# Gather stages of a graph network kernel: GpSimd waits for VectorE before the third and the fifth gather of a group

## The chip, the cores and the metric

The kernel runs on one core of a Trainium2 chip. The metric is the device time of one launch in microseconds (us), the median of several runs. A profile of one more execution gives the trace: TensorE (PE; its weight loads are PEld), VectorE (DVE), ScalarE (ACT), GpSimd (POOL) and SyncE (SP), which issues most of the plain transfers.

## The reference

3125 nodes with 256 features, 53125 edges sorted by target. Two layers follow each other, each a graph step and a feed-forward step with experts. The change touches the two graph steps:

```python
# first graph step: attention over the edges (8 heads of 32)
Q, K, V = (n @ Wq), (n @ Wk), (n @ Wv)             # n = layernorm(x)
score = (Q[src] * K[tgt]).sum(-1) * scale + edge_attr @ We
attn  = segment_softmax(score, tgt)
x = x + segment_sum(attn * V[tgt], tgt) @ Wo + bo
x = x + ffn0(layernorm(x))                         # top-1 of 8 experts
# second graph step: messages from source nodes
f   = layernorm(x)
msg = (f[src] @ W1 + (f[src] * f[tgt]) @ W2) / scale(src, tgt)
agg = segment_sum(msg, tgt)
x = x + normalise(leaky_relu(f @ W1 + agg + b))
x = x + ffn1(layernorm(x))                         # top-2 of 8 experts
```

## The kernel before

The kernel is written as a row of blocks with hand-made orders: each engine has its own list of instructions, and semaphores hold them together. The edges stand as 128 partitions of 420 successive edges (J = 420). Both gather stages go over the 420 columns in NK = 84 groups of G = 5.

**First gather stage** (block of lines 704 to 1021). For column u of group n GpSimd issues an indirect DMA that fetches the 128 rows of Q of the sources into `qr[:, n % GQ, u]`, a ring of GQ = 8 groups (line 810). TensorE expands the K rows of the targets with one-hot matrices into `psK`, in three banks of two, two and one columns (line 908). VectorE makes part of the one-hots for the next group (lines 980, 1006, 1008), waits for the five gathers of group n, multiplies `qr` by the three banks one after another (line 1013; each raises `s_kfree`, which started at 3) and reduces the whole group over the heads' 32 elements (line 1016; raises `s_free`). Before group n with n >= 8 GpSimd waits for `s_free >= n - 7`, that is, for the reduction of group n - 8.

**Second gather stage** (block from line 2283). `pair_rows` holds the normalised rows `f`. For each column, VectorE keeps a running sum along the partition, `sum = previous * same + row` (line 2379), where `same` is 0 at the first edge of a target. Each sum depends on the one before, so each raises VectorE's own semaphore `dve_order` and the next waits for it (`link`). Behind the first sum of a group VectorE raises `s_acc` (line 2382), by which ScalarE may copy out the group before (line 2461) and SyncE store it; behind the fifth it raises `s_free7` (line 2383). The rows come in one of two ways:

- by a gather of GpSimd into `fr[:, n % GI, u]`, a ring of GI = 4 groups (line 2321); before group n with n >= 4 GpSimd waits for `s_free7 >= n - 3`, that is, for the fifth sum of group n - 4;
- for the fifth column of 48 of the groups (those in `PG`) by TensorE: VectorE makes a one-hot matrix of the sources (line 2367), TensorE multiplies it with three bf16 parts of `f` in 75 matmuls (line 2341), and ScalarE copies the result into `fr`. A short matmul (line 2332) hands the sources of the next such column to VectorE; TensorE issues it in the midst of the 75.

At the beginning of this block VectorE and ScalarE split `f` into the three parts, in 15 pieces (VectorE's lines 2355 and 2362), with the first two groups of sums between them. Later groups of sums also carry the moments of the next layer norm (lines 2406, 2407) or its application (line 2414) for one tile of nodes each.

A semaphore increment that stands alone (`v.sem_inc`) is an instruction of its own in the engine's list. A wait rides on the instruction behind it, where that has no other one; else it is an instruction of its own too.

Of the kernel before, what the change touches and what calls it, by code (L numbers as in the profile page):

```python
# [18 lines left out]
G = 5  # L19
# [7 lines left out]
GI = 4  # L27
GQ = 8
# [26 lines left out]
class Order:  # L55
# [5 lines left out]
    def link(self, eng, ins):  # L61
        ins.then_inc(self.sem, 1)
        self.n += 1
        eng.wait_ge(self.sem, self.base + self.n)
# [9 lines left out]
def build(nc, x, src, dst, edge_attr_64, L0_gnn_Wq, L0_gnn_Wk, L0_gnn_Wv, L0_gnn_We, L0_gnn_Wo, L0_gnn_bo,  # L74
# [13 lines left out]
    def sem(name):  # L88
        return top.enter_context(nc.semaphore(name))
# [7 lines left out]
    with top:  # L97
# [62 lines left out]
        def inverse_root(v, y, a, t):  # L160


            link = lambda ins: dve_order.link(v, ins)
            link(nc.vector.tensor_scalar(y.bitcast(I32), a.bitcast(I32), 1, None, ALU.logical_shift_right))
            link(nc.vector.tensor_scalar(y.bitcast(I32), y.bitcast(I32), -1.0, float(0x5F3759DF), ALU.mult, ALU.add))
            for _ in range(3):
                link(nc.vector.tensor_tensor(t, y, y, ALU.mult))
                link(nc.vector.scalar_tensor_tensor(t, t, -0.5, a, ALU.mult, ALU.mult))
                link(nc.vector.scalar_tensor_tensor(y, t, 1.5, y, ALU.add, ALU.mult))
# [61 lines left out]
        def sem1(name):  # L231
            sems1.append(nc.alloc_semaphore(name=name))
            return sems1[-1]
# [4 lines left out]
        with ExitStack() as st:  # L238
# [463 lines left out]
        s_kt, s_kabs, s_kta, s_kx, s_kfree, s_dT, s_dk, s_dst1 = (sem1(n) for n in (  # L702
            "k_onehots", "k_distances", "k_onehots_act", "k_expanded", "k_banks_free", "dots_turned", "dots_kept", "dots_stored"))
        with ExitStack() as st:
# [99 lines left out]
            @block.gpsimd  # L804
            def _(pool):
                for n in range(AHEAD, NK):
                    if n >= GQ:
                        pool.wait_ge(s_free, n - GQ + 1)
                    for u in range(G):
                        nc.gpsimd.indirect_dma_start(out=qr[:, n % GQ, u, :], out_offset=None, in_=q_rows,  # L810
                                                     in_offset=bass.IndirectOffsetOnAxis(ap=src_t[:, n, u:u + 1], axis=0))\
                          .then_inc(s_got[n % GQ], 16)

                for s in sems0:
                    pool.sem_clear(s)
# [1460 lines left out]
        NORMS = MOMENTS + T + 1  # L2276
        PIECES = [(i, u, min(u + 2, G)) for i in range(NG) for u in range(0, G, 2)]
        s_chunk = [sem(f"f_chunk{n}_loaded") for n in range(AT)]
        s_hi7, s_rest7, s_mid7, s_lo7 = (sem(n) for n in ("f_high", "f_rest", "f_middle", "f_low"))
        s_cols7, s_colb, s_named7 = sem("sources_float"), sem("sources_wide"), sem("sources_on_all")  # L2280
        s_oh7, s_pe7, s_pek7 = sem("onehots7_made"), sem("rows7_by_pe"), sem("rows7_by_pe_kept")
        carry_row = sb(top, "carry_row", [E, D])
        with ExitStack() as st:
# [15 lines left out]
            def sums(n, u):  # L2299

                return psA[:, n % 2, u * D:(u + 1) * D]

            def by_pe(n, u):

                return u == G - 1 and n in PG

            def piece(m):

                i, a, b = PIECES[m]
                return (chunk[:, i % AT, a:b, :].rearrange("p u d -> p (u d)"), psP[0:P, m % 2, 0:(b - a) * D],  # L2310
                        [f_part[:, c, i * G + a:i * G + b, :].rearrange("p u d -> p (u d)") for c in range(3)])

            @block.gpsimd
            def _(pool):
                for n in range(NK):
                    if n >= GI:
                        pool.wait_ge(s_free7, n - GI + 1)
                    for u in range(G):
                        if by_pe(n, u):
                            continue  # L2320
                        nc.gpsimd.indirect_dma_start(out=fr[:, n % GI, u, :], out_offset=None, in_=f_rows,  # L2321
                                                     in_offset=bass.IndirectOffsetOnAxis(ap=f_at[:, n * G + u:n * G + u + 1], axis=0))\
                          .then_inc(s_got7[n % GI], 16)
# [23 lines left out]
            @block.vector  # L2347
            def _(v):
                link = lambda ins: dve_order.link(v, ins)

                def rest(m):

                    _, whole, part = piece(m)
                    v.wait_ge(s_hi7, m + 1)
                    link(nc.vector.tensor_tensor(whole, whole, part[0], ALU.subtract))
                    v.sem_inc(s_rest7, 1)

                def low_part(m):

                    _, whole, part = piece(m)  # L2360
                    v.wait_ge(s_mid7, m + 1)
                    nc.vector.tensor_tensor(part[2], whole, part[1], ALU.subtract).then_inc(s_lo7, 1)

                def one_hots(k):

                    v.wait_ge(s_named7, k + 1)
                    nc.vector.tensor_tensor(onehot[:, k % 2], psP[0:P, k % 2, D:D + E].unsqueeze(1).to_broadcast([P, T, E]),  # L2367
                                            node_f[:].unsqueeze(2).to_broadcast([P, T, E]), ALU.is_equal).then_inc(s_oh7, 1)

                def add(n):  # L2370

                    v.wait_ge(s_got7[n % GI], sum(16 for m in range(n % GI, n + 1, GI) for u in range(G) if not by_pe(m, u)))
                    if n >= 2:
                        v.wait_ge(s_kept7, n - 1)
                    for u in range(G):
                        prev = sums(n, u - 1) if u else sums(n + 1, G - 1)
                        if by_pe(n, u):
                            v.wait_ge(s_pek7, PG.index(n) + 1)
                        link(nc.vector.scalar_tensor_tensor(sums(n, u), prev, same[:, n * G + u:n * G + u + 1],  # L2379
                                                            fr[:, n % GI, u, :], ALU.mult, ALU.add))  # L2380
                        if u == 0:
                            v.sem_inc(s_acc, 1)  # L2382
                    v.sem_inc(s_free7, 1)

                nc.vector.tensor_copy(cols7[:], src_i[:, G - 1::G]).then_inc(s_cols7, 1)
                link(nc.vector.tensor_tensor(rsq_deg[:], rsq_deg[:], has_in[:], ALU.mult))
                link(nc.vector.memset(sums(1, G - 1), 0.0))
                n = 0
                for m in range(len(PIECES)):
                    rest(m)  # L2390
                    if m:
                        low_part(m - 1)
                    if m % 5 == 4 and m < 10:
                        add(n)
                        n += 1
                low_part(len(PIECES) - 1)
                for n in range(n, NK):
                    if n + 2 in PG:
                        one_hots(PG.index(n + 2))
                    add(n)  # L2400
                    if MOMENTS <= n < MOMENTS + T:
                        t = n - MOMENTS
                        if t % G == 0:
                            v.wait_ge(s_sum[t // G], 32)
                            v.sem_inc(carrier, 1)
                        link(nc.vector.bn_stats(stats6[:], x_sb[:, t, :]))
                        link(nc.vector.bn_aggr(mv6[:, t, :], stats6[:]))
                    if n == MOMENTS + T:
                        link(nc.vector.tensor_scalar(var6, mv6[:, :, 1], LN_EPS, None, ALU.add))
                        inverse_root(v, inv_dev6[:], var6, root_t[:, 0:T])  # L2410
                        link(nc.vector.tensor_tensor(inv_dev6[:], inv_dev6[:], has_in[:], ALU.mult))
                    if NORMS <= n < NORMS + T:
                        t = n - NORMS
                        nc.vector.tensor_scalar(n_sb[:, t, :], x_sb[:, t, :], mv6[:, t, 0:1], inv_dev6[:, t:t + 1],
                                                ALU.subtract, ALU.mult)
                v.sem_inc(s_acc, 1)

            @block.scalar
            def _(act):
# [10 lines left out]
                def middle_part(m):  # L2430

                    _, whole, part = piece(m)
                    act.wait_ge(s_rest7, m + 1)
                    nc.scalar.activation(part[1], whole, ACT.Copy).then_inc(s_mid7, 1)
# [477 lines left out]
```

## Time and profile before

| | us |
|---|---|
| median of three runs | 2183.23 (2180.49 to 2189.46) |
| the profiled execution, its own time | 2188.38 |
| its span, first to last instruction | 2186.7 |
| TensorE busy | 1793.6 (82%) |
| VectorE busy | 1298.2 (59%) |
| GpSimd busy | 1153.1 (53%) |
| ScalarE busy | 926.6 (42%) |

Busy shares are means over stages that differ, so they tell little about one stage. In the rows below a line names the source line, the engine, the operation and out<-in by the tiles' names. "idle before" is the time in which that engine did nothing just ahead of these instructions, and "<-" names what ended it: "issue" means that nothing the profile shows was waited for, and a "q" behind an engine's name means its sequencer. Register, semaphore and branch instructions are not counted as busy.

### The profile page before, as it was taken

How to read it: one execution, taken by the hardware profiler on the slowest of the kernel's cores; microseconds unless marked ns; L12 is line 12 of the kernel's file. 1: busy time of each engine (PE TensorE's matmuls, PEld its weight loads, DVE VectorE, ACT ScalarE, POOL GpSimd, SP SyncE). 2: the span in 40 equal slices, each digit the busy share in tenths (PEclk: the TensorE clock that was granted, in tenths of full speed). 3: DMA queues.
4: the chain of work that ended last, by engine and by line, in shares of the span. 5: the costliest groups of instructions: out<-in, count | busy, mean ns of one | idle time of the engine just before them, and what ended most of it. 6: DMA issues, size and time to landing. Idle time of an engine off the chain costs nothing. (4 is left out here: it accounts for less than half of the span.)

```text
span 2186.7 us, 40874 instructions
## 1 busy us (share of the span) xinstructions
PE 1793.6 (82%) x12824; PEld 1515.7 (69%) x12825; DVE 1298.2 (59%) x2717; ACT 926.6 (42%) x1836; POOL 1153.1 (53%) x1158
## 2 busy tenths in 40 slices
PE   5727887888776799789709999999778699999996
PEld 4615766666555677566408888788767699999995
DVE  7326986777768643436568899899748622222221
ACT  4515765555543344446452222222235534343341
POOL 2667777777770400036567777677540044454452
PEclk9957987787878799889959999999988699999998
DMA  3588665555566164457577866666641567777775
GB/s 94 128 179 199 170 163 154 152 156 153 154 163 138 39 179 118 147 149 224 171 199 253 263 219 218 200 231 221 230 143 36 181 204 194 199 191 193 198 192 145
DMA packets 201875, 379.40 MB, mean 174 GB/s; under 512 B 43573, under 2 KB 137706, under 8 KB 201551
## 3 DMA queue, kind: packets, MB, share of 16 engines
q1 hardware_dynamic: 136743, 223.25, 33.9%
q0 software_dynamic: 64176, 152.51, 26.6%
q10 hardware_dynamic: 840, 2.16, 0.3%
q8 instruction: 64, 1.05, 0.2%
q14 instruction: 52, 0.43, 0.1%
HBM read 273.60 MB, written 107.64 MB: 174 GB/s over the span
## 5 line engine op out<-in xcount | busy, mean ns | idle before, releaser
L810 POOL DMA_INDIRECT qr<-q_rows,src_t x415 | 406.0, 978 | 128.7 <-issue 123.8
L2341 PE MATMUL psP<-f_part,onehot 125*128 125x256 bf16 x3600 | 409.2, 275 | 26.3 <-DVE onehot L2367 26.2
L2321 POOL DMA_INDIRECT fr<-pair_rows,dst_i x372 | 355.0, 954 | 125.3 <-issue 110.0
L2341 PEld LDWEIGHTS psP<-f_part,onehot 125*128 125x128 bf16 x3600 | 353.5, 99 | 73.5 <-DVE onehot L2367 30.6
L908 PE MATMUL psK<-kp,oh_k 126*128 x1680 | 278.1, 327 | 98.4 <-DVE qr L1013 67.9
L908 PEld LDWEIGHTS psK<-kp,oh_k 126*128 126x128 bf16 x1680 | 189.0, 114 | 169.8 <-issue 103.8
L1922 ACT ACTIVATE m1hT<-m1psH,m1par 128x128 f32<-128x128 f32 x448 | 127.7, 368 | 251.0 <-PE m1psH L1942 251.0
L2379 DVE SCALAR_TENSOR_TENSOR psA<-psA,same,fr 128x256 f32<-128x256 f32 x420 | 206.4, 491 | 35.7 <-DVE psA L2379 15.6
L1942 PEld LDWEIGHTS m1psH<-m1xT,n_rows 128*128 128x128 f32 x1792 | 208.7, 192 | 3.7 <-DVE m1xT L2005 0.9
L1942 PE MATMUL m1psH<-m1xT,n_rows 128*128 128x128 f32 x1792 | 209.1, 275 | 0.7 <-DVE m1xT L2005 0.7
L1965 PE MATMUL m1psY<-w_all,m1hT 128*128 x896 | 203.7, 380 | 0.0
L1013 DVE TENSOR_TENSOR qr<-qr,psK 128x512 f32<-128x512 f32 (+1 forms) x252 | 136.1, 592 | 105.1 <-DMA qr<-q_rows,src_t 102.4
L1887 POOL DMA_INDIRECT sum<-m1yr,to_i x56 | 90.9, 1622 | 188.6 <-DVE m1yr L2027 185.7
L1965 PEld LDWEIGHTS m1psY<-w_all,m1hT 128*128 128x128 f32 x896 | 165.9, 190 | 21.4
L2461 ACT ACTIVATE acc<-psA 128x1280 f32<-128x1280 f32 x84 | 103.8, 1236 | 174.6 <-DVEq L2382 163.3
L2367 DVE TENSOR_TENSOR onehot<-psP,node_f 125x3200 bf16<-125x3200 f32 x48 | 167.5, 3489 | 7.4 <-PE psP L2332 5.2
L831 ACT ACTIVATE dist<-loc,k_neg 126x640 bf16<-126x640 bf16 x170 | 130.8, 820 | 65.3 <-DMA loc<-locals_ 39.1
L1016 DVE TENSOR_REDUCE dots<-qr 128x40 f32<-128x1280 f32 x84 | 125.0, 1488 | 2.9
L2023 DVE TENSOR_TENSOR m1yr<-m1psY,m1b 128x256 f32<-128x256 f32 x56 | 23.8, 424 | 163.0 <-PE m1psY L1965 163.0
L835 ACT ACTIVATE oh_k<-dist,ones 126x1280 bf16<-126x1280 bf16 x85 | 115.8, 1362 | 10.1
L2206 PE MATMUL m0psY<-w_first,m0hT 128*64 x448 | 104.1, 387 | 2.5 <-ACT n_rows L2182 2.3
L2209 PE MATMUL m0psY<-n_rows,m0hT 128*64 128x256 f32 x448 | 104.2, 387 | 0.0
(506 smaller groups left out, 2834.8 us busy)
## 6 DMA issues: line engine op xcount, KB each, us to landing
n_rows<-in_L_ffn_W_dram SPq DMA_DIRECT2D x56, 1024.0 KB
run_rows<-acc SPq DMA_DIRECT2D x84, 640.0 KB
loc<-locals_ SPq DMA_DIRECT2D x85, 157.5 KB
ea<-in_edge_attr_dram SPq DMA_DIRECT2D x84, 140.0 KB
w_first<-in_L_ffn_Wd_dram SPq DMA_DIRECT2D x8, 1024.0 KB, 11.6
w_all<-in_L_ffn_W_dram SPq DMA_DIRECT2D x8, 1024.0 KB, 10.0
m1b<-in_L_ffn_b_dram SPq DMA_DIRECT2D x56, 128.0 KB, 2.9
qr<-q_rows,src_t POOLq DMA_INDIRECT x420
```

What stands on the lines that cost most here:

```text
L810: nc.gpsimd.indirect_dma_start(out=qr[:, n % GQ, u, :], out_offset=None, in_=q_rows, in_offset=bass.IndirectOffsetOnAxis(ap=src_t[:, n, u: ...
L831: last = nc.scalar.activation(dist[:, c - CD, :], loc[:, slot, :], ACT.Abs, bias=k_neg[:, c:c + 1])
L908: last = nc.tensor.matmul(psK[:, m, (u - a) * D:(u - a + 1) * D], oh_k[:, K_SLOT[g], c, u * E:(u + 1) * E], kp[:, bass.ds(first[u] + c, 1) ...
L1013: nc.vector.tensor_tensor(row[:, a:b].rearrange("p u d -> p (u d)"), row[:, a:b].rearrange("p u d -> p (u d)"), psK[:, m, 0:(b - a) * D], ...
L1016: nc.vector.tensor_reduce(dots[:, :, at].rearrange("p h u -> p u h"), row.rearrange("p u (h d) -> p u h d", h=H), AX.X, ALU.add).then_inc( ...
L1922: last = nc.scalar.activation(hT[s][:, m, :], psH[s][:, m * 128:(m + 1) * 128], ACT.Gelu, bias=par[s][:, m:m + 1] if own_w1 else b1_0[:, m ...
L1942: last = nc.tensor.matmul(psH[s][:, m * 128:(m + 1) * 128], w1[s if own_w1 else 0][:, k, m * 128:(m + 1) * 128], xT[s][:, k, :], start=(k ...
L1965: last = nc.tensor.matmul(psY[:, s, 0:D], hT[s][:, m, :], w, start=(m == 0), stop=(m == KC - 1))
L2321: nc.gpsimd.indirect_dma_start(out=fr[:, n % GI, u, :], out_offset=None, in_=f_rows, in_offset=bass.IndirectOffsetOnAxis(ap=f_at[:, n * G ...
L2341: last = nc.tensor.matmul(psP[:, k % 2, 0:D], onehot[:, k % 2, t, :], f_part[:, c, t, :], start=(t == 0 and c == 0), stop=(t == T - 1 and ...
L2367: nc.vector.tensor_tensor(onehot[:, k % 2], psP[0:P, k % 2, D:D + E].unsqueeze(1).to_broadcast([P, T, E]), node_f[:].unsqueeze(2).to_broad ...
L2379: link(nc.vector.scalar_tensor_tensor(sums(n, u), prev, same[:, n * G + u:n * G + u + 1], fr[:, n % GI, u, :], ALU.mult, ALU.add))
```

## The change

Both gather loops of GpSimd get two more waits. In the first stage, before the third and the fifth gather of group n, GpSimd waits for the first and the second product of group n - 7, by the count that these raise already. In the second stage it waits for the first and the third sum of group n - 3, and since no semaphore counts single sums, VectorE raises a new one, `s_sum7`, behind each of the 420 sums. Where a fifth row comes from TensorE, the fifth wait falls away with the gather.

```diff
                     if n >= GQ:
                         pool.wait_ge(s_free, n - GQ + 1)
                     for u in range(G):
+                        if n >= GQ and u in (2, 4):
+                            pool.wait_ge(s_kfree, (n - GQ + 1) * 3 + 3 + u // 2)
                         nc.gpsimd.indirect_dma_start(out=qr[:, n % GQ, u, :], out_offset=None, in_=q_rows,
...
+        s_sum7 = sem("columns7_summed")
...
                     for u in range(G):
                         if by_pe(n, u):
                             continue
+                        if n >= GI and u in (2, 4):
+                            pool.wait_ge(s_sum7, (n - GI + 1) * G + u - 1)
                         nc.gpsimd.indirect_dma_start(out=fr[:, n % GI, u, :], out_offset=None, in_=f_rows,
...
                         link(nc.vector.scalar_tensor_tensor(sums(n, u), prev, same[:, n * G + u:n * G + u + 1],
                                                             fr[:, n % GI, u, :], ALU.mult, ALU.add))
+                        v.sem_inc(s_sum7, 1)
                         if u == 0:
                             v.sem_inc(s_acc, 1)
                     v.sem_inc(s_free7, 1)
```

## Rows read from the trace of the kernel before

**Rows 1.** Costliest groups of the page: busy, mean ns of one | idle before.
```profile
L810 POOL DMA_INDIRECT qr<-q_rows,src_t x415 | 406.0, 978 | 128.7 <-issue 123.8
...
L2321 POOL DMA_INDIRECT fr<-pair_rows,dst_i x372 | 355.0, 954 | 125.3 <-issue 110.0
...
L2379 DVE SCALAR_TENSOR_TENSOR psA<-psA,same,fr 128x256 f32<-128x256 f32 x420 | 206.4, 491 | 35.7 <-DVE psA L2379 15.6
...
L1013 DVE TENSOR_TENSOR qr<-qr,psK 128x512 f32<-128x512 f32 (+1 forms) x252 | 136.1, 592 | 105.1 <-DMA qr<-q_rows,src_t 102.4
...
L2367 DVE TENSOR_TENSOR onehot<-psP,node_f 125x3200 bf16<-125x3200 f32 x48 | 167.5, 3489 | 7.4 <-PE psP L2332 5.2
```

**Rows 2.** Line 810: what ended GpSimd's idle time (us, times).
```profile
  issue: 123.8, 406
  DVE dots L1016: 4.9, 9
```

**Rows 3.** Timeline of GpSimd, first stage: start, us, instruction [idle before].
```profile
184.77 0.95 POOL L810 DMA_INDIRECT qr<-q_rows,src_t  x1 [0.30 <-issue]
...
190.80 0.95 POOL L810 DMA_INDIRECT qr<-q_rows,src_t  x1 [2.45 <-DVE dots L1016]
```

**Rows 4.** Busy time in one stretch: PE, PEld, DVE, ACT, POOL, clock, DMA.
```profile
1133.00:1577.00 444.00, 412.62 (x3696) 364.38 (x3695) 391.68 (x546) 126.56 (x176) 326.35 (x342) 0.97 0.71 231
```

**Rows 5.** TensorE's waits, 1140 to 1577 us.
```profile
PE psP L2341 <- DVE onehot L2367: 26.2, 13, 12.0
```

**Rows 6.** VectorE's waits for others, 1133 to 1577 us (total, times, longest).
```profile
DVE psA L2379 <- DMA fr<-pair_rows,dst_i: 7.1, 5, 2.3
DVE onehot L2367 <- PE psP L2332: 5.2, 9, 2.0
...
DVE psA L2379 <- ACT fr L2457: 1.9, 1, 1.9
DVE psA L2379 <- ACT acc L2461: 1.7, 3, 0.6
```

**Rows 7.** Line 2321, 1140 to 1577 us: GpSimd's wait for slots, landing times.
```profile
  DVEq L2383: 8.1, 9
...
DMA to landing us min/median/max: 2.7/3.5/6.9
```

**Rows 8.** Timeline of ScalarE at the second stage's end.
```profile
1576.74 1.24 ACT L2461 ACTIVATE acc<-psA 128x1280 f32<-128x1280 f32 x1 [1.10 <-DVEq L2416]
```

**Rows 9.** Timeline of VectorE, first stage, at the first full ring.
```profile
187.40 1.61 DVE L1013 TENSOR_TENSOR qr<-qr,psK 128x512 f32<-128x512 f32 x3
...
192.14 0.69 DVE L1013 TENSOR_TENSOR qr<-qr,psK 128x512 f32<-128x512 f32 x1
```

**Rows 10.** Timeline of VectorE, second stage: two groups of sums.
```profile
1135.95 0.49 DVE L2379 SCALAR_TENSOR_TENSOR psA<-psA,same,fr 128x256 f32<-128x256 f32 x1 [0.23 <-DVE psA L2379]
1136.60 2.08 DVE L2379 SCALAR_TENSOR_TENSOR psA<-psA,same,fr 128x256 f32<-128x256 f32 x4 [0.15 <-DVE psA L2379]
1138.90 0.49 DVE L2379 SCALAR_TENSOR_TENSOR psA<-psA,same,fr 128x256 f32<-128x256 f32 x1 [0.23 <-DVE psA L2379]
```

**Rows 11.** Timeline of VectorE: moments behind a group of sums, twice.
```profile
1309.04 0.43 DVE L2406 BATCH_NORM_STATS2 stats<-x_sb 125x6 f32<-125x256 f32 x1 [0.27 <-DVE psA L2379]
...
1316.00 0.43 DVE L2406 BATCH_NORM_STATS2 stats<-x_sb 125x6 f32<-125x256 f32 x1 [0.15 <-DVE psA L2379]
```

**Rows 12.** VectorE's groups of instructions, 1090 to 1577 us: the pieces.
```profile
L2355 DVE TENSOR_TENSOR psP<-psP,f_part 125x512 f32<-125x512 f32 (+1 forms) x15 | 9.2, 611 | 12.6 <-ACT psP L2428 12.3
```

**Rows 13.** Timeline of TensorE around its longest idle time.
```profile
1386.94 2.47 PE L2341 MATMUL psP<-f_part,onehot 125*128 125x256 bf16 x21 [0.47 <-DVE onehot L2367]
...
1399.71 4.66 PE L2341 MATMUL psP<-f_part,onehot 125*128 125x256 bf16 x21 [4.18 <-DVE onehot L2367]
1404.16 0.63 PE L2332 MATMUL psP<-ident,col_wide 128*125 128x128 f32 x2
1404.59 8.61 PE L2341 MATMUL psP<-f_part,onehot 125*128 125x256 bf16 x75
```

## Prediction

> **What bounds the kernel now.** I read the list of costliest groups first, because it shows which lines the change sits on. Lines 810 and 2321 are the two GpSimd gathers, 415 and 372 of them [rows 1]. In the first stage a gather is busy 978 ns on average, and GpSimd's idle time of 123.8 us before them is "issue", 0.30 us ahead of nearly each one: a pitch of about 1.26 us, 6.3 us for a group of five. VectorE's products (line 1013) idle 102.4 us for those gathers in the same list. So GpSimd's own issuing paces the first stage and VectorE trails it. The line's own view agrees: GpSimd was released by VectorE's reduction, that is, by a slot that came free, only 9 times, 4.9 us in all [rows 2]. It is early in the stage, while VectorE starts late, that GpSimd has filled all eight slots: the gather at 190.80 is the first that stood for a slot, 2.45 us [rows 3].
>
> In the second stage I looked at the stretch from 1133 us, where TensorE's part begins, to 1577 us, where the last sum is made. There TensorE is busy 412.6 us of 444, VectorE 391.7, GpSimd 326.4 [rows 4]. Three engines are close together, so their waits decide. TensorE waits for VectorE's one-hots 26.2 us, of which 12.0 is the start [rows 5]. VectorE waits for others 7.1 + 5.2 + 1.9 + 1.7 = 15.9 us [rows 6]. GpSimd stands 8.1 us for a slot [rows 7]. VectorE's idle time for other engines is thus under 4% of the stretch: its 391.7 busy, those 15.9, and the rest, 36 us, is time between dependent instructions of its own. VectorE is the engine to add nothing to, and every copy out and store of the stage follows its sums (ScalarE's last copy at 1576.74 waits for VectorE's sequencer [rows 8]).
>
> **The change in the first stage.** No instruction is added to VectorE: the waits read a count that the products already raise. On GpSimd a wait rides on the gather it precedes; the gathers that already carry one (the first of each group) stand at the same 0.30 us as those that carry none, also where the releaser named is VectorE [rows 2]. I cost a met wait at 0: of those 9 releases one took 2.45, and the other eight come to (4.9 - 2.45) / 8 = 0.306 us, against 123.8 / 406 = 0.305 where nothing was waited for. The upper bound is 0.01 us each, 1.5 us for the 152 new waits, and no gain. Unmet waits matter only where GpSimd is a whole ring ahead. For the group whose third gather began at 184.77, the new condition is the first product of the group that began at 187.40; one product takes 0.69 us [rows 9], so the third gather moves to 187.40 + 0.69 = 188.1, the fourth and fifth follow at 1.26 us (190.6), and the next group starts at 191.9 instead of 190.80 [rows 3]: +1.1 us. After it VectorE runs faster than GpSimd and the slots are free long before. I take +1.1, between 0 (it is hidden at the stage's end) and 1.1. Queued behind the waiting gather are only later gathers; who waits for these is VectorE, whose next groups were loaded long ago at that point.
>
> **The change in the second stage: the added increments.** Line 2386 of the changed kernel puts one more semaphore increment of VectorE's own behind each of 420 sums. The trace has what that costs. Behind the first sum of a group stands such an increment already (line 2382): the next sum starts 0.15 to 0.16 us later. The other four of the group have none between them, and take 2.08 us together [rows 10]: with 0.491 each [rows 1] that leaves (2.08 - 4 x 0.491) / 3 = 0.04 us between two. The increment costs 0.155 - 0.04 = 0.116 us, because it waits for the sum's completion and the next sum is dispatched only after it. A second increment behind the first costs about the same again: at 1309.04 two stand in a row and the gap is 0.27, where one gives 0.15 [rows 11]: 0.12. So a group gains three new gaps behind sums 2 to 4 (0.35 us), and one second increment behind the first and one behind the fifth sum (0.24): 0.59 us. The lower bound of a second one is 0.08, from the gap of 0.23 where one increment and one wait stand in a row [rows 10]; nothing excludes 0 if the two overlap. The first two of the 84 groups lie ahead of 1133, between pieces where VectorE idles 12.3 us for ScalarE [rows 12]; that covers their 1.2 us, and they would cost it if the cover were gone. For the other 82: 82 x 0.59 = 48.4 us (42 by the 0.08 and 28.7 by 0).
>
> The Trainium skill, page "VectorE: DVE Perf Modes", section "The DRAIN you can't avoid", measures eight copies with a semaphore after each as long as eight with one after the last and says that the semaphore costs nothing extra. By it the sum would be 1.1 instead of 49.5 us. The rows above differ: there the increment is an instruction of its own between two dependent sums.
>
> **What of it is absorbed.** VectorE's 15.9 us of idling for others shrink when VectorE comes later. The 7.1 us for gathers go whole, since GpSimd keeps its pitch and gains on VectorE. The 8.8 us for TensorE and ScalarE go only in part, because those chains start from VectorE's one-hots and come later too; I take half, 4.4. Bounds are 0 and 15.9. Net: 48.4 - 11.5 = 36.9 us, and with the first stage 38.0.
>
> **The new waits in the second stage.** GpSimd will now stand for slots in most of the stage, and more finely: third gather behind the first sum of group n-3, fifth behind its third sum. That costs nothing while group n lands before VectorE gets there. From the third sum of n-3 to the first of n VectorE has two sums (1.1 us), two groups of sums (2 x 2.9) and at least one one-hot (3.5): 10.4 us, against 0.3 + 0.95 to issue the fifth gather and 3.5 to 6.9 for it to land [rows 7], at most 8.2. Cover by 2.2 us at the worst.
>
> **Sum.** The profiled execution took 2188.4 us on a span of 2186.7; 2188.4 + 38.0 = 2226.4. It lies 5.2 us over the median of the three runs, 2183.2, against which I state the forecast: 2183.2 + 38.0 = 2221.
>
> **The rivals.** A difference of under 0.5%, 10.9 us, is about what a measurement of this kernel can't tell from no change: 2172.3 to 2194.1 counts as the same.
>
> *Increments are free.* If VectorE's sequencer runs them beside the sums, only the first stage's 1.1 us is left: 2184. Against it stand 84 gaps of 0.15 us behind line 2382; for it, only the page above. 7%.
>
> *Second increments are free.* Then 28.7 - 11.5 + 1.1 = 18.3, so 2201.5. One row speaks against it. 9%.
>
> *TensorE's clock falls.* With VectorE later, TensorE idles longer between its runs of 75. After 4.18 us of idling 21 matmuls took 4.66 us, where 21 of the run before took 2.47, and the next run took 8.61 again [rows 13]: 2.2 us lost, the granted clock being lower there (mean 0.97 in the stretch [rows 4]). If every one of 47 runs lost that, each would be 8.5 + 2.2 + 0.4 = 11.1 with its naming, 522 us against some 470 that VectorE leaves them: 52 more, 2273. It decides only from about (470 / 47 - 8.6) / 2.5, over half of the runs, as VectorE's own pace of 10.0 us a run hides fewer. A few more us are likely, up to 2233 with nothing absorbed. 8%.
>
> *Gathers come too late.* The new waits starve VectorE, if a landing takes over 9 us. A whole us in each of 80 groups would give 2301; the longest landing of 6.9 speaks against it. 3%.
>
> *Faster.* Spreading the gathers could spare GpSimd disturbance by VectorE: 978 ns a gather in the first stage [rows 1] against 954 in the second is 415 x 0.024 = 10 us, and the 7.1 us of waiting could go: 2166, if the increments were free as well. It decides where increments cost under 0.07 us a group. The Trainium skill, page "SBUF — State Buffer", tells of VectorE's two-port operations locking GpSimd out while it writes descriptors; no row here shows that pairs would escape it. 3%.
>
> **How the numbers follow.** The forecast itself reaches from 2210 (42 - 15.9 + 1.1 = 27 us) to 2233 (48.4 + 1.1 = 49.5, nothing absorbed) and has 70%. The range 2204 to 2238 takes in half of the free-second-increment case and the mild end of the clock case, and leaves out about 2 in 10. Slower: 70 + 9 + 8 + 3 = 90%; same 7%; faster 3%.
>
> **What would show it.** After the change the gap ahead of the second to fourth sum of a group should be 0.15 us instead of 0.04, ahead of the second 0.27; the idle time in front of the sums (35.7 us in rows 1) should rise by 35 to 45 us, TensorE's wait for one-hots from 26.2 to 50 or more, VectorE's for gathers fall under 2; GpSimd's idle time ahead of the gathers of line 2326 should rise and be put down to VectorE's sequencer; the first stage should keep its length within 2 us. The prediction is wrong if the gaps stay at 0.04, if VectorE gets long waits for gathers, or if TensorE's runs stretch past 10 us in number.

## The result

The changed kernel takes 2222.2 us (median of 8), the kernel before 2186.4 (median of 8). The ratio is 1.0166 with a 95% interval of 1.0148 to 1.0184: 36.3 us more (32.4 to 40.2), at a forecast of 38.0. The profiled execution took 2216.7 us on a span of 2214.6 and was quicker than all eight, while the one profiled before was 2.0 us over its median; so the two profiles differ by less than the medians do: the span is 27.9 us longer.

The page of the changed kernel, costliest groups (to [rows 1]):

```profile
L812 POOL DMA_INDIRECT qr<-q_rows,src_t x415 | 407.4, 982 | 127.4 <-issue 109.1
...
L2326 POOL DMA_INDIRECT fr<-pair_rows,dst_i x372 | 355.6, 956 | 153.8 <-issue 88.3
...
L2384 DVE SCALAR_TENSOR_TENSOR psA<-psA,same,fr 128x256 f32<-128x256 f32 x420 | 206.3, 491 | 64.2 <-DVE psA L2384 28.3
```

In the first stage nothing moved: GpSimd is idle 127.4 us ahead of its gathers instead of 128.7, and from the first gather to the last it takes 533.5 us instead of 533.4. In the second, GpSimd's idle time rose by 28.5, and so did VectorE's ahead of its sums. VectorE's busy time did not: a sum takes 491 ns as before. What grew stands between the instructions.

Timeline of VectorE in the changed kernel, the same two groups as in [rows 10]:

```profile
1135.27 0.49 DVE L2384 SCALAR_TENSOR_TENSOR psA<-psA,same,fr 128x256 f32<-128x256 f32 x1 [0.31 <-DVE psA L2384]
1136.02 2.41 DVE L2384 SCALAR_TENSOR_TENSOR psA<-psA,same,fr 128x256 f32<-128x256 f32 x4 [0.25 <-DVE psA L2384]
1138.74 0.49 DVE L2384 SCALAR_TENSOR_TENSOR psA<-psA,same,fr 128x256 f32<-128x256 f32 x1 [0.31 <-DVE psA L2384]
```

Four sums take 2.41 us instead of 2.08, so each of the three gaps in them grew by 0.11. The gap ahead of the second sum went from 0.15 to 0.25, that between groups from 0.23 to 0.31. Per group that is 0.33 + 0.10 + 0.08 = 0.51 us. The trace also holds the increments themselves: in the first group of [rows 10] the increment of line 2382 starts 0.04 us behind the end of the sum, which is where the next sum starts if there is none, and the next sum starts 0.115 us behind the increment. In the changed kernel the two increments behind a first sum start 0.10 us apart.

Busy time of the stretch from the third group's first sum to the last sum (with 0.8 us ahead of it and 0.5 behind), columns as in [rows 4]:

```profile
1131.00:1607.50 476.50, 420.66 (x3696) 366.51 (x3696) 391.63 (x547) 127.80 (x177) 329.79 (x345) 0.96 0.66 216
```

The same work of VectorE (391.6 against 391.7 us busy) takes 475.2 us instead of 443.5, counted from the start of that first sum to the end of the last. What VectorE waits for others in it, to [rows 6]:

```profile
DVE onehot L2372 <- PE psP L2337: 2.1, 4, 0.7
DVE psA L2384 <- ACT acc L2467: 0.5, 1, 0.5
...
DVE psA L2384 <- DMA fr<-pair_rows,dst_i: 0.4, 1, 0.4
```

15.9 us have become 3.0 (0.5 of each stands just ahead of the first sum). Gathers, which held VectorE for 7.1 us, now hold it once, for 0.4. What is left are VectorE's own gaps between its instructions: 443.5 - 391.7 - 15.4 = 36.4 us before, 475.2 - 391.4 - 2.5 = 81.3 now. TensorE's wait for the one-hots, to [rows 5]:

```profile
PE psP L2346 <- DVE onehot L2372: 49.7, 24, 13.6
```

And what ended GpSimd's idle time ahead of the gathers of the second stage (to [rows 7]; L2386 is the new increment):

```profile
  issue: 80.1, 263
  DVEq L2386: 50.9, 70
  DVEq L2389: 4.2, 8
```

GpSimd stands 55 us for VectorE instead of 8, and it costs next to nothing, as VectorE waits for these gathers only those 0.4 us.

In the first stage, GpSimd's timeline at its first full ring, to [rows 3]:

```profile
182.81 1.08 POOL L812 DMA_INDIRECT qr<-q_rows,src_t  x1 [0.30 <-issue]
185.14 0.95 POOL L812 DMA_INDIRECT qr<-q_rows,src_t  x1 [1.25 <-DVE qr L1015]
...
189.04 0.96 POOL L812 DMA_INDIRECT qr<-q_rows,src_t  x1 [0.31 <-issue]
```

The third gather of that group stands 1.25 us for a product, and the next group's first, which stood 2.45 us before, no longer stands at all. One wait took the other's place.

### The profile page after: what moved, and what is told of

Read it like the earlier page. It is cut to its first block and busy times, and to the rows that moved or that the text cites. A ratio compares the mean times of both kernels' runs of the same rounds, so it can differ in the third digit from the quotient of the medians.

```text
span 2214.6 us, 41246 instructions
## 1 busy us (share of the span) xinstructions
PE 1796.5 (81%) x12824; PEld 1513.5 (68%) x12825; DVE 1297.2 (59%) x2717; ACT 927.9 (42%) x1836; POOL 1156.2 (52%) x1158
## 5 line engine op out<-in xcount | busy, mean ns | idle before, releaser
L812 POOL DMA_INDIRECT qr<-q_rows,src_t x415 | 407.4, 982 | 127.4 <-issue 109.1
L2346 PE MATMUL psP<-f_part,onehot 125*128 125x256 bf16 x3600 | 417.1, 277 | 50.0 <-DVE onehot L2372 49.7
```

What stands on the lines that cost most here:

```text
L2346: last = nc.tensor.matmul(psP[:, k % 2, 0:D], onehot[:, k % 2, t, :], f_part[:, c, t, :], start=(t == 0 and c == 0), stop=(t == T - 1 and ...
```

## The experiments

The theory: VectorE's 420 increments make the time, GpSimd's waits make none. The rivals: the waits make it; second increments in a row are free; TensorE's clock multiplies it. All times are compared with runs of the kernel before on the same chip. The third column is worked out from the ratio and its interval; the difference of two medians can deviate from it by some 2 us:

| kernel | ratio | us over the kernel before |
|---|---|---|
| the change | 1.0166 (1.0148 to 1.0184) | 36.3 (32 to 40) |
| first stage's waits only | 1.0018 (1.0005 to 1.0030) | 3.9 (1.1 to 6.6) |
| increments only, no waits | 1.0153 (1.0135 to 1.0170) | 33.4 (29.5 to 37) |
| all waits, no increments | 1.0010 (0.9994 to 1.0027) | 2.2 (-1.3 to 5.9) |
| increments twice | 1.0356 (1.0338 to 1.0373) | 77.8 (74 to 82) |
| one increment a group | 1.0056 (1.0038 to 1.0074) | 12.2 (8 to 16) |
| two in a row, no waits | 1.0073 (1.0044 to 1.0101) | 15.9 (10 to 22) |
| none at all, without waits | 0.9999 (0.9983 to 1.0015) | -0.2 (-3.7 to 3.3) |
| none at all, with waits | 0.9999 (0.9986 to 1.0012) | -0.2 (-3.1 to 2.6) |
| all waits two groups later (n-1) | 1.0589 (1.0566 to 1.0612) | 129 (124 to 134) |
| all waits one group later (n-2) | 1.0067 (1.0041 to 1.0094) | 14.6 (9 to 20) |

**The first stage's waits alone** (against the kernel before):

```diff
+                        if n >= GQ and u in (2, 4):
+                            pool.wait_ge(s_kfree, (n - GQ + 1) * 3 + 3 + u // 2)
```

> Only the two waits of the first gather stage, no new semaphore. If VectorE's 420 increments make the whole 36 us, this one is 0 to 1.1 us over the kernel before (2186 to 2188): GpSimd's steady pitch of 1.26 us a gather is not touched, and one gather near 185 us stands for a product. If the waits on GpSimd cost time by themselves, it lies clearly above: 152 of the 310 or so waits are here, so some 2200.

Measured 2189.2 us against 2185.8, 3.9 us more. That is far from the 21 us that the rival wants for 152 of the 264 new waits (the expectation took some 310 of them), but the interval lies just above nothing, with the forecast 1.1 at its lower end. The stage itself does not show it. Line 812 in this kernel's profile:

```profile
L812 POOL DMA_INDIRECT qr<-q_rows,src_t x415: 949/953/1411, 123.9 to 657.6; - x139
...
  issue: 111.9, 367
  DVE qr L1015: 13.5, 42
  DVE dots L1018: 1.8, 6
```

From the first to the last gather it takes 533.7 us, in the kernel before 125.4 to 658.8, 533.4. Met waits stand at the same pitch: (13.5 + 1.8) / 48 = 0.32 us, against 111.9 / 367 = 0.305. Where the rest of the 3.9 us would be, if it is real, stays open.

**The increments alone** (against the changed kernel):

```diff
-                        if n >= GQ and u in (2, 4):
-                            pool.wait_ge(s_kfree, (n - GQ + 1) * 3 + 3 + u // 2)
...
-                        if n >= GI and u in (2, 4):
-                            pool.wait_ge(s_sum7, (n - GI + 1) * G + u - 1)
```

> VectorE raises the new count behind each of the 420 sums, but nobody waits for it, in neither stage. If the increments make the cost: the whole of it, 2222 within 4 us, with 0.25 us ahead of a group's second sum, 0.15 ahead of the third to fifth, and GpSimd waiting for whole slots only. If GpSimd's waits make the cost: 2186.

Measured 2220.0 us, 33.4 more than before. The increments make the cost even though nobody waits for them. VectorE's timeline in this kernel has the changed kernel's gaps:

```profile
1134.77 0.49 DVE L2380 SCALAR_TENSOR_TENSOR psA<-psA,same,fr 128x256 f32<-128x256 f32 x1 [0.32 <-DVE psA L2380]
1135.51 2.41 DVE L2380 SCALAR_TENSOR_TENSOR psA<-psA,same,fr 128x256 f32<-128x256 f32 x4 [0.25 <-DVE psA L2380]
```

**All waits, and the sums raise the count themselves** (against the changed kernel):

```diff
-                        link(nc.vector.scalar_tensor_tensor(sums(n, u), prev, same[:, n * G + u:n * G + u + 1],
-                                                            fr[:, n % GI, u, :], ALU.mult, ALU.add))
-                        v.sem_inc(s_sum7, 1)
+                        nc.vector.scalar_tensor_tensor(sums(n, u), prev, same[:, n * G + u:n * G + u + 1],
+                                                       fr[:, n % GI, u, :], ALU.mult, ALU.add).then_inc(s_sum7, 1)
+                        v.wait_ge(s_sum7, n * G + u + 1)
```

> All waits of the change in both stages, but the count is raised by the sums themselves (they raise it in place of VectorE's order semaphore, and the next sum waits for it), so VectorE has not one instruction more than before. If the increments make the cost: the kernel before, 2183 to 2190, with 0.04 us between sums 2 to 5. If GpSimd's waits make it: 2222. If spacing the gathers helped anything under the increments' cost, it would show here as a time under 2183.

Measured 2187.3 us, 2.2 more, with nothing inside the interval. The same waits of GpSimd, without the instruction on VectorE, cost nothing that this measurement can tell, and they gain nothing either. VectorE's timeline in it:

```profile
1139.67 0.49 DVE L2384 SCALAR_TENSOR_TENSOR psA<-psA,same,fr 128x256 f32<-128x256 f32 x1 [0.23 <-DVE psA L2384]
1140.32 2.08 DVE L2384 SCALAR_TENSOR_TENSOR psA<-psA,same,fr 128x256 f32<-128x256 f32 x4 [0.15 <-DVE psA L2384]
```

Both gaps and the 2.08 are those of [rows 10]. These two runs settle the main question: 33.4 without waits, 2.2 without increments.

**Increments twice** (against the changed kernel; GpSimd waits for twice the count):

```diff
                         v.sem_inc(s_sum7, 1)
+                        v.sem_inc(s_sum7, 1)
...
-                            pool.wait_ge(s_sum7, (n - GI + 1) * G + u - 1)
+                            pool.wait_ge(s_sum7, 2 * ((n - GI + 1) * G + u - 1))
```

> The changed kernel with two increments behind each sum (GpSimd's waits for twice the count). A second one in a row costs 0.10 us by the changed kernel's trace (0.25 against 0.15), and VectorE has only some 3 us of idling for others left to absorb it: 82 x 5 x 0.10 = 41, less 3, so 2260 (2250 to 2268). If increments cost by what they make of TensorE's clock, more: TensorE would idle some 2 us in every run of 75 and lose 2 us in most of them, 2280 and up. If second increments are nearly free: 2222 to 2230.

Measured 2263.6 us, 41.4 over the changed kernel's 2222.2. VectorE's timeline in it:

```profile
1139.98 0.49 DVE L2384 SCALAR_TENSOR_TENSOR psA<-psA,same,fr 128x256 f32<-128x256 f32 x1 [0.41 <-DVE psA L2384]
1140.82 0.49 DVE L2384 SCALAR_TENSOR_TENSOR psA<-psA,same,fr 128x256 f32<-128x256 f32 x1 [0.34 <-DVE psA L2384]
1141.55 0.49 DVE L2384 SCALAR_TENSOR_TENSOR psA<-psA,same,fr 128x256 f32<-128x256 f32 x1 [0.24 <-DVE psA L2384]
```

Each further one in a row adds 0.09 to 0.10 us (0.15 to 0.24, 0.25 to 0.34, 0.31 to 0.41). The second set of 420 costs 41 us, somewhat more than the first one's 36, though each of its increments is cheaper: hardly any waiting is left to absorb it (VectorE waits 2.1 us for others instead of 3.0). The stretch takes 515.0 us, 39.8 more than in the changed kernel, and VectorE's own gaps in it come to 515.0 - 392.6 - 1.6 = 120.8, 39.5 more. So the gaps are the whole of it. TensorE waits 78.6 us for one-hots here, and its mean granted clock over the stretch is 0.94 of full speed instead of 0.96; that adds nothing to speak of beyond the sum, so the clock does not multiply the cost in this range.

**One increment a group** (against the changed kernel; the third gather uses the count that the first sum raises already):

```diff
-                        v.sem_inc(s_sum7, 1)
+                        if u == 2:
+                            v.sem_inc(s_sum7, 1)
...
-                        if n >= GI and u in (2, 4):
-                            pool.wait_ge(s_sum7, (n - GI + 1) * G + u - 1)
+                        if n >= GI and u == 2:
+                            pool.wait_ge(s_acc, n - GI + 2)
+                        if n >= GI and u == 4:
+                            pool.wait_ge(s_sum7, n - GI + 2)
```

> The whole change with one new increment a group instead of five: only behind the third sum; the third gather waits for the count that the first sum raises already. 82 x 0.116 = 9.5 us of VectorE's time. If the first microseconds are absorbed (VectorE's waiting for others falls from 15.9 us): 2 to 8 us over the kernel before, 2188 to 2194. If cost goes straight with the number of increments, a fifth of 36: 2193.

Measured 2198.6 us, 12.2 more. Both expectations missed. The price of one is as expected, 0.15 instead of 0.04 ahead of the fourth sum, as VectorE's timeline in this kernel has it (two sums, a gap, two sums):

```profile
1138.60 1.02 DVE L2386 SCALAR_TENSOR_TENSOR psA<-psA,same,fr 128x256 f32<-128x256 f32 x2 [0.15 <-DVE psA L2386]
1139.78 1.02 DVE L2386 SCALAR_TENSOR_TENSOR psA<-psA,same,fr 128x256 f32<-128x256 f32 x2 [0.15 <-DVE psA L2386]
```

So 82 x 0.11 = 9 us, inside the interval of 8 to 16, and little of it was absorbed: VectorE still waits 5.9 + 5.0 + 1.6 + 1.0 = 13.5 us for others in this kernel, and its stretch is 8.4 us longer than before. The idle 15.9 us are thus no reserve that is used up first. That they go only as VectorE falls behind throughout is a reading of these profiles, not tested by itself.

**Two in a row, nobody waits** (against the changed kernel; all four lines of the waits are gone too):

```diff
-                        v.sem_inc(s_sum7, 1)
+                        if u in (0, G - 1):
+                            v.sem_inc(s_sum7, 1)
```

> Two new increments a group, nobody waits for them: behind the first and the fifth sum, where one stands already. By the changed kernel's trace such a second one costs 0.10 and 0.08 us: 82 x 0.18 = 14.8 us, less 2 to 4 absorbed, so 2198 (2194 to 2203). If second increments were free, 2187; if they cost as much as a first one and nothing is absorbed, 82 x 0.24 = 20, 2207.

Measured 2196.9 us against 2181.1, 15.9 more (10 to 22). Second increments are not free, which ends that rival. Whether 2 to 4 us are absorbed here the interval can't tell; in the one profile VectorE's waits for others fell to 4.5 + 1.9 + 1.3 + 1.2 = 8.9 us, 7.0 less than before, and the stretch is only 8.8 us longer.

**No increments at all** (against the changed kernel, beside the sums that raise the count; the four lines of the waits are gone):

```diff
-                        pool.wait_ge(s_free7, n - GI + 1)
+                        pool.wait_ge(s_sum7, (n - GI + 1) * G)
...
-                        if u == 0:
-                            v.sem_inc(s_acc, 1)
-                    v.sem_inc(s_free7, 1)
...
-                v.sem_inc(s_acc, 1)
...
-                        act.wait_ge(s_free7, n + 1 - GI + 1)
+                        act.wait_ge(s_sum7, (n + 1 - GI + 1) * G)
...
-                    act.wait_ge(s_acc, n + 2)
+                    act.wait_ge(s_sum7, min((n + 1) * G + 1, NK * G))
```

> The other direction: the sums raise the count themselves, and it also takes the place of the two increments that a group of the kernel before had (behind its first and its fifth sum); GpSimd, ScalarE wait for it at the same places as before, and the new waits are left out. VectorE loses two instructions a group, 0.116 + 0.08 to 0.116 us, 16 to 19 us in all. If VectorE alone bounds the second stage: 2168 to 2171. If GpSimd's pitch (372 x 1.257 = 467.6 us from 1094.3 on, so 1562, and a landing and a group of sums behind it, 1568 to 1569, against 1576.5 now) and TensorE's 412 us hold the rest: 3 to 8 us less than before, 2178 to 2183.

Measured 2187.2 us against 2187.4: no gain that shows (-3.7 to 3.3), where 3 to 8 us less were expected. VectorE's instructions did get closer; most of what it saved has become waiting. Its waits for others in this kernel:

```profile
DVE psA L2380 <- DMA fr<-pair_rows,dst_i: 16.4, 8, 3.6
DVE onehot L2368 <- PE psP L2333: 9.7, 10, 2.2
DVE psA L2380 <- ACT fr L2455: 2.1, 4, 0.7
DVE psA L2380 <- ACT acc L2459: 1.8, 3, 0.7
```

That is 30.0 us instead of 15.9. At the stage's end VectorE stands for the last gathers:

```profile
1558.39 2.61 DVE L2380 SCALAR_TENSOR_TENSOR psA<-psA,same,fr 128x256 f32<-128x256 f32 x5 [2.40 <-DMA fr<-pair_rows,dst_i]
1564.64 2.60 DVE L2380 SCALAR_TENSOR_TENSOR psA<-psA,same,fr 128x256 f32<-128x256 f32 x5 [3.65 <-DMA fr<-pair_rows,dst_i]
```

GpSimd's own pitch, 372 x 1.257 = 467.6 us, nearly fills the stage, which takes 477.3 us from the first gather to the last sum. That this pitch is the bound now is read from these waits; no run varied it. In the one profile the stretch of sums is 4.6 us shorter (438.9 us); in the medians that can't be seen, and the kernel with the first stage's waits only, whose second stage is that of the kernel before, is 2.0 us off by itself (441.5).

**The same with all waits of the change** (the four lines of the waits put back).

> As the kernel without increments, but with all the waits of the change in both stages. If the waits cost nothing: the same as that kernel within 3 us. If they cost GpSimd a little once its pitch is the bound, up to 5 us more.

Measured 2187.8 against 2187.4, the same. No version here beats the kernel before.

**The waits later, to lose their cover.** With the count on the sums, the second stage's waits are for group n-1, and in another kernel for n-2:

```diff
-                            pool.wait_ge(s_sum7, (n - GI + 1) * G + u - 1)
+                            pool.wait_ge(s_sum7, (n - 1) * G + u - 1)
```

> The count rides on the sums, so VectorE has no instruction more, but in the second stage GpSimd's third and fifth gather wait for the first and third sum of group n-1 instead of n-3: the cover of the waits is gone. Third gather 0.3 us after the first sum, fifth 2.5 us later, landing 3.5 us after that, so the first sum of the next group not before 6.8 us after the first of this one where five rows are gathered (36 groups), 5.6 where four are (44), 6.2 on average against 5.4 now: 80 x 0.8 = 64 us, 2250 (2225 to 2280), with VectorE waiting for gathers instead of 7 us for 50 and more. If waits of GpSimd are harmless wherever they stand: 2186.

Measured 2316.3 us, 129 more, twice what was expected. That GpSimd's waits become VectorE's where the cover is gone is shown: VectorE's waits for gathers in this kernel are

```profile
DVE psA L2384 <- DMA fr<-pair_rows,dst_i: 95.6, 29, 8.0
DVE onehot L2372 <- PE psP L2337: 16.8, 12, 2.3
```

up to 1580 us, with 128 us of the stage still ahead; over the whole stage it waits 126.3 us for gathers, in 39 places, instead of 7.1. The size was wrong because the expectation set a mean of 6.2 us for the gathers' path against a mean of 5.4 for VectorE's. The two don't average: a group takes the longer of the two. VectorE's timeline in this kernel, the first sums of four groups:

```profile
1301.87 0.49 DVE L2384 SCALAR_TENSOR_TENSOR psA<-psA,same,fr 128x256 f32<-128x256 f32 x1 [3.28 <-DMA fr<-pair_rows,dst_i]
...
1308.83 0.48 DVE L2384 SCALAR_TENSOR_TENSOR psA<-psA,same,fr 128x256 f32<-128x256 f32 x1
...
1317.58 0.48 DVE L2384 SCALAR_TENSOR_TENSOR psA<-psA,same,fr 128x256 f32<-128x256 f32 x1
...
1323.74 0.49 DVE L2384 SCALAR_TENSOR_TENSOR psA<-psA,same,fr 128x256 f32<-128x256 f32 x1 [2.65 <-DMA fr<-pair_rows,dst_i]
```

A group with a one-hot ahead of it takes 7 us or more from the one before, as always; one without takes 6.2 now and not the 3.6 it needs.

> As the kernel whose waits stand at group n-1, but at group n-2: between that one (2316) and n-3 (2187). The gathers of a group then have from the first sum of n-2 to the first of n: two groups of VectorE's, of which at least one has a one-hot, 3.5 + 7.0 = 10.5 us at the least, against 0.3 + 2.5 + 3.1 to 7.4 us for issue and landing. If the cover counts: no cost yet, 2184 to 2195, though GpSimd waits more often. If waits that hold GpSimd back cost as such: clearly over 2200.

Measured 2197.9 us against 2181.1, by the ratio 14.6 more: not the free ride that was expected. GpSimd's timeline near the beginning of the stage:

```profile
1121.24 0.95 POOL L2326 DMA_INDIRECT fr<-pair_rows,dst_i  x1 [0.30 <-issue]
1134.38 0.95 POOL L2326 DMA_INDIRECT fr<-pair_rows,dst_i  x1 [12.19 <-DVE psA L2384]
```

Here GpSimd stands 12.2 us for the third group's first sum, which VectorE makes only after the 15 pieces. The cover of later groups holds, but GpSimd's gathers take nearly the whole stage, and the head start lost is missing afterwards: VectorE waits 22.8 us for gathers instead of 7.1, and its stretch is 12.3 us longer. That this one wait is the whole 14.6 is read from the trace; it wasn't varied by itself.

## Why the prediction was right, and where it wasn't

- **What bounds the stages.** Right. The first stage kept its length; the second grew by what VectorE's own gaps grew, less the waits that went.
- **The price of a first increment.** Right: 0.116 us forecast, from the existing gap behind line 2382, and 0.11 measured.
- **The price of a second one.** Mis-sized: 0.12 taken, 0.10 behind the first sum and 0.08 to 0.09 behind the fifth measured. In the one row used (0.27 at 1309.04) the second increment is another one, which also waits for a load. In VectorE's timeline of the changed kernel the moments stand 0.24 us behind a fifth sum with its two increments (0.15 with one before), and 0.35 where that other one follows as a third:

```profile
1309.13 0.43 DVE L2412 BATCH_NORM_STATS2 stats<-x_sb 125x6 f32<-125x256 f32 x1 [0.24 <-DVE psA L2384]
...
1316.71 0.43 DVE L2412 BATCH_NORM_STATS2 stats<-x_sb 125x6 f32<-125x256 f32 x1 [0.35 <-DVE psA L2384]
```

  The stated lower value of 0.08 was the nearer one. By the two groups shown, 82 x 0.51 = 41.8 us instead of 48.4; over the whole stretch VectorE's own gaps grew by 81.3 - 36.4 = 44.9.
- **What is absorbed.** 11.5 forecast; VectorE's waits fell by 15.9 - 3.0 = 12.9. The gathers' share went nearly whole (7.1 to 0.4), as forecast; of the other 8.8 us 6.2 went, where half was taken. That half had no row behind it, so its closeness is partly luck, and how much goes varies: in one profile each, 2.4 us with one increment a group, 7.0 with two, 12.9 with five.
- **The sum.** 44.9 us of gaps, less 12.9 of waits and 0.3 of busy time, are the 31.7 us by which the profiles differ from the third group's first sum to the last sum's end (443.5 to 475.2). The forecast for this stage was 48.4 - 11.5 = 36.9, so it was 5 us too high there. That the medians differ by 36.3 and not by some 32 no row explains; single executions of the changed kernel spread from 2218 to 2230 us. So the mechanism was right, and that 38.0 came so near to 36.3 is partly luck.
- **The first stage.** 1.1 us forecast, and the place was right: the third gather of that group did stand for a product. But that wait replaced the next group's instead of adding to it, and the profile shows no loss. The 3.9 us of the kernel with these waits alone are open.
- **The new waits of the second stage.** Right that they are covered: 2.2 us without increments, where VectorE waits 7.6 us for gathers instead of 7.1. The cover was reckoned by landing times alone, and by that reckoning, carried over to group n-2 in a later expectation, the waits should have been free there too; they cost 14.6 us by another way, the lost head start.
- **TensorE's clock.** The runs after long idling were slower as forecast (21 matmuls in 3.92 us after 3.77 us of idling, where 2.47 is usual): the granted clock over these matmuls was 0.59 of full speed, so for the most part the lower level of 1.2 GHz. Over the run behind it was 1.00, that is 2.4 GHz, and this run took 8.35 us. TensorE's timeline of the changed kernel:

```profile
1416.50 3.92 PE L2346 MATMUL psP<-f_part,onehot 125*128 125x256 bf16 x21 [3.77 <-DVE onehot L2372]
1420.26 0.39 PE L2337 MATMUL psP<-ident,col_wide 128*125 128x128 f32 x2
1420.48 8.35 PE L2346 MATMUL psP<-f_part,onehot 125*128 125x256 bf16 x75
```

  It never came to decide: VectorE's gaps and waits add up to the whole growth of the stage.
- **What should be seen.** The gap ahead of the second sum is 0.25 (0.27 forecast), that ahead of the third to fifth 0.15 (the prediction says ahead of the "second to fourth", but its working has it behind these). TensorE's wait came to 49.7 (50 or more forecast), the waits for gathers to 0.4 (under 2). The idle time ahead of the sums rose by 28.5, not by 35 to 45: it also holds the sums' waits for others, which fell from 10.7 to 0.9, and part of the new gaps stands ahead of the moments, the normalisation and the one-hots, which follow the two increments behind a fifth sum.
- **The Trainium skill's "VectorE: DVE Perf Modes", section "The DRAIN you can't avoid".** Its statement that a semaphore after each instruction costs nothing extra agrees with the kernel in which the sum raises the count itself (2.2 us, gaps of 0.04 within the 2.08), and not with an increment that is an instruction of its own (0.11 us each).

## What to carry to other kernels

On the engine that bounded this stage, a count raised by the instruction itself cost nothing that could be measured, and one raised by an instruction behind it cost 0.08 to 0.11 us between two dependent instructions, hundreds of times over. Before adding a wait, ask which instruction raises its count. GpSimd's waits were harmless here while the rows still landed in time and while GpSimd kept its head start; both have to be looked at.

## What the runs showed of the hardware

- Of increments in a row behind a dependent instruction, the first adds 0.11 us and each further one 0.08 to 0.10 us.
- A wait that is already met and rides on a GpSimd gather costs under 0.02 us: 0.32 us of idle time where one was named, 0.305 where none was.
- Taking the increments off VectorE cut its own gaps from 36.4 to 16.7 us and gave nothing in the medians: its waits for gathers rose from 7.1 to 16.4 us, those for TensorE from 5.2 to 9.7.
